# Two table projections moved behind group 1's products with C, with products of constants in their old place

### What does this kernel compute?

```python
h = einsum('bsf,fd->bsd', x, W) + pe          # 16 images, 1024 tokens, 29 features, 512 columns
h = concatenate([cls_tok, h], axis=1)
u = einsum('btd,nd->btn', layernorm(h), B)    # 128 states
h_scaled = cumsum(u * inv_decay_t, axis=1)
h = h + einsum('btn,dn->btd', h_scaled * decay_t, C)
n = layernorm(h)
...  # nibbles of n are decoded; marked tokens go through three small layers (n -> y)
h = h + y
```

### What does the change do?

The projections of table tiles 4 and 5 leave their place ahead of `scan(1)` and go behind `hidden(1, 4)`, group 1's last product with C, ahead of `scan(2)`. Sixteen products of a constant matrix with itself, whose result nobody reads, stand where they were. ScalarE's two copies of the projections move from behind `sqrt1(1)` to behind the square of group 1's tile 3.

```diff
-    WARM, WARM_MORE = 7, 3
+    WARM, WARM_MORE, WARM_ON = 7, 3, 16
...
             copy_pe(3)
             sqrt1(1)
-            for k in range(TPG, TPG + 2):
-                copy_pe(k)
             act.wait_ge(ld_wf, 16)
...
                     square(g, 3)
+                    copy_pe(TPG)
+                    copy_pe(TPG + 1)
                     square(g, TPG)
                     sqrt2(g)
                     copy_pe(TPG + 2)
...
             ins.then_inc(cls_state, 1)
-            project_pe(TPG)
-            project_pe(TPG + 1)
+
+            for _ in range(WARM_ON):
+                t.matmul(bank[6][:, 0:P], mean_ones[:, :], mean_ones[:, :], start=True, stop=True)
             scan(1)
...
                     hidden(g, TPG)
+                    project_pe(TPG)
+                    project_pe(TPG + 1)
                     scan(e)
                     project_pe(TPG + 2)
                     project_pe(TPG + 3)
```

### What does the profiler show before the change?

How to read it: one execution, slowest core, us unless ns; L and a number is a source line. 1 busy time by engine, 2 the same in 40 slices (tenths; PEclk the granted TensorE clock), 3 DMA queues, 4 the chain that set the end, 5 groups by cost and what they waited for, 6 DMA issues and landing times.

```text
span 92.5 us, 1421 instructions; the slowest of 8 cores (87.3 to 92.5 us)
## 1 busy us (share of the span) xinstructions
PE 73.6 (80%) x377; PEld 53.4 (58%) x377; DVE 61.1 (66%) x306; ACT 42.9 (46%) x95; POOL 26.5 (29%) x60
## 2 busy tenths in 40 slices
PE   5955903999399997698999999899997899999100
PEld 5744904999398571487465875475534576756000
DVE  0299439622833679989999798997998289700600
ACT  5122068011015048057977694377953979043000
POOL 5073000029100939105795313501343031000000
PEclk9999996558859999999999999999999999999985
DMA  1998899999999951000000000091001900299130
GB/s 35 157 143 108 149 335 338 295 159 232 240 213 381 303 135 12 1 0 1 0 4 0 7 4 0 0 385 70 4 0 51 399 3 11 109 372 342 31 67 11
DMA packets 10349, 11.81 MB, mean 128 GB/s; under 512 B 4638, under 2 KB 6430, under 8 KB 10336
## 3 DMA queue, kind: packets, MB, share of 16 engines
q1 hardware_dynamic: 10336, 11.66, 46.7%
HBM read 7.46 MB, written 4.20 MB: 126 GB/s over the span
## 4 chain that ended last, share of the span: by engine, by line
PE 34%; DVE 25%; DMA 14%; SPq 11%; issue 9%; ACT 4%; DVEq 1%
DMA peT<-in_peT 14%; PE bank L1076 8%; PE bank L1044 4%; SPq L306 4%; DVE h L740 3%; DVE terms L834 3%; PE bank L1075 3%; PE bank L1133 3%; ACT o_sb L469 3%; PE bank L1119 2%; DVE first_hit L764 2%; DVE state_in L710 2%; PE bank L1124 2%; PE bank L1058 2%; DVE rs L691 2%
## 5 line engine op out<-in xcount | busy, mean ns | idle before, releaser
L1076 PE MATMUL bank<-wc_sb,stateT 128*128 128x512 f32 x32 | 16.3, 591 | 0.0
L469 ACT ACTIVATE o_sb<-h,h_sum 128x512 f32<-128x512 f32 x17 | 12.2, 717 | 7.6 <-DVE h L740 7.6
L1044 PE MATMUL bank<-BW,peT 128*128 128x160 f32 x64 | 13.7, 382 | 2.3 <-DMA peT<-in_peT 2.3
L1044 PEld LDWEIGHTS bank<-BW,peT 128*128 128x128 f32 x64 | 12.6, 255 | 2.6 <-issue 2.6
L477 ACT ACTIVATE o_sb<-h,out_bias,out_scale 128x512 f32<-128x512 f32 x17 | 12.4, 803 | 2.0 <-POOL out_bias L414 2.0
L740 DVE SCALAR_TENSOR_TENSOR h<-bank,pe_sb 128x512 f32<-128x512 f32 x16 | 11.0, 685 | 1.7 <-PE bank L1076 1.6
L1058 PE MATMUL bank<-pe_u,k_sb 128*128 128x160 f32 x32 | 7.5, 340 | 3.6 <-DVE r_x L625 3.6
L1075 PE MATMUL bank<-w_x,xT 128*128 128x512 f32 x16 | 9.3, 578 | 1.1 <-DVE h L740 0.8
L1058 PEld LDWEIGHTS bank<-pe_u,k_sb 128*128 128x128 f32 x32 | 5.8, 215 | 5.4 <-issue 5.2
L386 POOL TENSOR_SCALAR xT<-xr 128x512 fp32r<-128x512 f32 x3 | 4.5, 1490 | 13.9 <-DMA xr<-in_x_rep 13.9
L432 POOL TENSOR_SCALAR sel<-k_sb,slot_of 128x80 fp32r<-128x80 f32 x13 | 6.2, 495 | 7.1 <-DVE slot_of L818 7.1
(11 more groups left out here) (146 smaller groups left out, 147.4 us busy)
## 6 DMA issues: line engine op xcount, KB each, us to landing
out<-o_sb SPq DMA_DIRECT2D x3, 1024.0 KB
peT<-in_peT SPq DMA_DIRECT2D x4, 512.0 KB, 11.9
pe_sb<-in_pe SPq DMA_DIRECT2D x4, 512.0 KB, 15.2
out<-o_sb SPq DMA_DIRECT2D x1, 640.0 KB
xr<-in_x_rep SPq DMA_DIRECT2D x2, 256.0 KB, 10.1
wc_sb<-in_wc SPq DMA_DIRECT2D x1, 512.0 KB, 8.8
xr<-in_x_rep SPq DMA_DIRECT2D x1, 512.0 KB, 17.5
BW<-in_bw SPq DMA_DIRECT2D x1, 320.0 KB, 3.9
```

What stands on the lines that cost most here:

```text
L469: a.activation(o_sb[:, i, :], h1[:, i, :], ACT.Square, bias=h_sum[:, i:i + 1], scale=-float(D), accum_out=h_sq[:, i:i + 1]).then_inc(h_squ ...
L1044: ins = t.matmul(ps_pe(k), peT[:, k, c, :], BW2[:, c, :], start=(c == 0), stop=(c == DC - 1))
L1076: t.matmul(ps_h[i % 2][:, :], stateT[:, g % 2, c * P:(c + 1) * P], CT, start=False, stop=True).then_inc(h_ready, 1)
```

### What were the times without the change?

| | before |
|---|---|
| time, median of 3 runs | 93.93 us |
| the profiled execution's own time | 94.41 us |
| its span, slowest core (core 1) | 92.5 us |
| spans of cores 0 to 7 | 90.0, 92.5, 87.3, 88.8, 91.8, 89.0, 91.2, 89.0 us |
| TensorE busy | 73.6 us, 80% of the span |
| VectorE busy | 61.1 us, 66% |
| ScalarE busy | 42.9 us, 46% |
| chain that ended last: TensorE, VectorE, DMA | 34%, 25%, 14% of the span |
| of it the transfer of the table (peT) | 14% of the span |

### Faster or slower?

Change in run time: -2.4%.

With the change the kernel took 91.94 us (median of 20 executions, 90.9 to 96.14) against 93.89 us before (20 executions, 92.82 to 103.92): the ratio is 0.976, 95% interval 0.973 to 0.979. Some executions of either kernel have cores that lag at a lower clock; the ratios leave those executions out. Beside the last experiments the changed kernel was timed again: 0.9705, 0.960 to 0.981.

The account below looks back on a forecast made before the run. Group 1's scan on the slowest core was held by the table wait and slow projections; starting it 2.0 us earlier, less 0 to 0.3 us, took 93.93 to 92.0 us, range 90.4 to 93.6 us (8 times in 10).

Parts of the forecast that it names:

- The mechanism: Ahead of group 1's scan on the slowest core: no table wait or slow projections, so the scan starts at 27.3 instead of 29.29 us.
- The constants' length and clock: Ahead of group 1's transposes: 16 products of 128 columns take about 3.3 us at full clock, ending near 26.5 us.
- the way to slower: Under the constants the clock falls to half: 6.6 us, scan 1.3 us later, 95.2 us; slower by over 2%: chance 0.06.
- The projections in their new place: Behind group 1's products with C: 2.07 us in a 1.59 us idle, at most 0.5 us sticking out, loss 0 to 0.3 us.
- The other cores: Cores waiting longer for the table should gain more; those waiting less do not end last; no size given.
- a filler that keeps the clock for the next few microseconds: Constants ahead of group 1's transposes: without the idle stretch the clock should stay up; no separate size given.

### Why was the prediction right?

The forecast was 92.0 us, in a range of 90.4 to 93.6 us, from a scan 1 (group 1's recurrence) that starts 2.0 us earlier on the slowest core, less at most 0.3 us. The kernel took 91.94 us, 2.4% less than before (interval 2.1 to 2.7%). The mechanism was right; that the sum came out so close is in part luck, as said below.

**The main cause.** In the kernel before, TensorE stood still for the table's third transfer (1.41 us on its slowest core, 5.1 and 5.5 us on two others) and then projected, on the slowest core at a granted clock of about 0.58 for 4.09 us, all of it ahead of the first scan, which needed none of it. The change takes both off that path: over the eight cores the first recurrence starts at 23.9 us instead of 27.3 us, the second at 34.7 instead of 36.6 us, and the mean span falls from 89.95 to 87.86 us. With that wait alone taken away, by projecting table tiles that had already landed, the first recurrence started at 23.8 us in the mean: the wait, and the low clock behind it, are the whole of that gain. The mean span of that kernel was 88.8 us, against 88.3 us with the change over all executions and 90.5 us for the kernel before beside it; its time is not settled, with 91.47 us in the one execution in which no core's clock fell far. With the wait kept and the constants put in front of the projections, these ran at the full rate and the first recurrence started at 25.7 us: so part of the gain is the clock.

**The constants' length and clock.** The forecast was 3.3 us at full clock, ending just behind the scaled states. They took 3.65 us with the clock at 1.00, and VectorE waited 0.61 us for the transposes instead of 3.12 us. The term was a tenth too small, and the way to slower, the clock falling under them, did not come. Before, the projections took 3.75 to 4.61 us behind the table's wait on seven of the eight cores, and the constants ran at their full rate on all eight; but on one core of before the projections took 2.41 us, the full rate, behind a wait of 2.46 us, and one core of after, waiting 1.04 us for its states behind the constants, then ran at 0.74. The Trainium skill, TensorE: Matmul & The Clock Gate, section HAM oscillation, says that a long enough wait for DMA between bursts of products throttles the clock again; the trace of before agrees on seven of the eight cores, with 0.58 behind the 1.41 us of the slowest, and not on the core that waited 2.46 us.

**The projections in their new place.** They were to fill TensorE's wait of 1.59 us for the scaled states of group 2 and stick out by at most 0.5 us, mostly hidden behind VectorE's class-token row, for a loss of 0 to 0.3 us. They took 2.17 us, and VectorE then waited 0.48 to 0.89 us for the transposes of the second scan, on all eight cores. This term was sized too small, and it is not the larger loss. The second recurrence came 9.3 us behind the first before and 10.8 us with the change. With a GpSimd subtraction on the first-layer weights issued in eight pieces it was 9.9 us: in the changed kernel that subtraction holds up a small VectorE addition ahead of the second scan for 0.85 to 2.08 us on seven of eight cores. So some 0.9 of the 1.5 us is a collision that the prediction did not have.

**The other cores, and the luck.** Cores that had waited longest for the table were to gain more. They did, at the first scan: on core 4 it started at 29.16 us in the profiled execution before and at 23.26 us in that of after. The mean core gained 3.4 us there, more than the 2.0 us forecast, and lost 1.5 us up to the second scan, more than the 0.3 us; 2.1 us was left at the end. The two errors cancel, and the sum is right by that. The forecast also took it that cores which wait less do not end last; but the slowest core of before was itself the one that had waited least (1.41 us against 1.55 to 5.49 us).

**What binds next is open.** On the slowest core of after it is the next load, 21 small loads of the last layers' weights, which SyncE is still issuing at 42 us and for which the gather waited 0.63 us. Two kernels that brought the second scan to 33.5 us (the subtraction in pieces) and 33.6 us (the projections of landed tiles) waited 1.88 and 2.02 us there on their slowest cores and ended no earlier. But with that wait put later the kernel took 91.53 us (ratio 0.966, 0.950 to 0.982), not told apart from the change itself, and with the pieces as well 92.11 us; so the loads are not shown to be the whole bound.

**What the prediction missed.** It took the constants for a filler that keeps the clock for the next few microseconds. For those they show no gain: without them the cores whose mean clock stayed above 0.87 end at 88.4 us in the mean, with them at 88.3 us, and the two of its 12 executions in which all cores did took 91.82 and 93.25 us. But in the other 10 two to six cores had a mean granted clock near 0.8 (in the trace that shows them, 0.81 from about 33 to 74 us), and the kernel took 100.9 and 100.6 us in two sets, against 94.4 and 94.3 us for the kernel before beside it; with 8 constants it was 4 of 6 executions and 100.7 us, with 16 none of 26. So in these runs the move paid only together with all 16 constants. That is a count, and no trace explains it: a kernel without constants and without the table's wait had no such core in 5 executions, which hints at the idle stretch in front of scan 1, but that is not shown.

### What carries over to other kernels?

Work that waits for a late load belongs behind the last step that does not need it, on an engine that runs in program order; what it gains can end at the next load that the engine meets, or in a collision that the earlier start brings about, so look up what the engines meet next before summing. An engine left idle by such a move can lower the clock of a whole stretch, so look at the granted clock of every core and at the spread over many executions, not at one median. Each of several cures for one loss may give nearly all of it alone, as three did here by the mean spans; their gains do not add.

### What did the runs show of the hardware?

- In the kernel with the move alone, two cores ran at a granted clock of 0.81 from 33 to 74 us, between the two levels of 1.2 and 2.4 GHz, and at 0.55 from 74 to 82 us. Over all kernels, 18 of the executions whose cores are on record had cores with a mean clock under 0.87, which ended at 94 to 103 us. They were always whole neighbouring pairs (0 and 1, 2 and 3, 4 and 5, 6 and 7): in that trace cores 2 and 3 of one die had mean clocks of 0.784 and 0.795 while cores 0 and 1 had 0.945 and 0.964. The Trainium skill, TensorE: Matmul & The Clock Gate, section Seeing it yourself, tells of a peak-current limiter that takes a whole die to 13/16 (0.8125) of the clock; the height agrees with 0.81, the reach does not, and that it was this limiter is not shown.
- A VectorE addition of 128x4 elements took 0.16 us when undisturbed and 0.85 to 2.08 us on seven of eight cores under a GpSimd subtraction, until that ended; with the subtraction in eight pieces it took 0.16 to 0.41 us on all eight, on six of them while the pieces ran. The subtraction itself took 2.35 us whole and 3.35 us in pieces. The Trainium skill, SBUF — State Buffer, section Who interferes with whom, says that a VectorE instruction with two inputs in SBUF contends with a GpSimd instruction that reads SBUF, for a port that only one of them can hold; these rows agree.
- On the slowest core of the changed kernel SyncE took 5.32 us to issue a load of 128 KB and 5.40 us for one of 32 KB, both behind the large loads, and about 0.6 us for most of the small ones after them; on its chain the last of these small weights lands at 44.2 us. What SyncE waits for in those 5 us is not shown.
